# Typed messages: a semaphore per gathered tile in place of one per supertile

### Which function is being tuned?

```python
def _L1_gnn_ref(h, weight, norm, src, dst, rel_type):
    transformed = jnp.einsum('ni,rio->rno', h, weight)
    msg = transformed[rel_type, src] * norm
    out = jax.ops.segment_sum(msg, dst, num_segments=h.shape[0])
    return out
...
x = x + _L1_gnn_ref(xn, L1_gnn_weight, edge_weight1, src, dst, edge_type_16) + _L1_mix_ref(...)[0]
```

### What does the change do?

In place of a semaphore for each slot (`G_in0` to `G_in6`) there is one for each slot and tile (`G_in00` to `G_in63`). Each gather signals its own. In `pe_near` the wait for a gather stands inside the loop over the four tiles, ahead of that tile's product; it waits for 16 where the old one waited for 64. In `pe_far` all four are still waited for ahead of the first product. The stage has two sets of semaphores, near and far, so it holds 42 more of them.

```diff
-        names = ["idx_ready", "hot_made", "hot_ready", "sup_done", "added", "shifted"] + [f"G_in{j}" for j in range(NEAR_SLOTS)]
+        names = ["idx_ready", "hot_made", "hot_ready", "sup_done", "added", "shifted"] + [f"G_in{j}{q}" for j in range(NEAR_SLOTS) for q in range(SUP)]
...
                     for q in range(SUP):
                         pool.indirect_dma_start(G[:, j % n, q, :], None, c.table1,
                                                 bass.IndirectOffsetOnAxis(idx[:, j, q:q + 1], 0)).then_inc(
-                            s[f"G_in{j % n}"], 16)
+                            s[f"G_in{j % n}{q}"], 16)
...
                 pe.wait_ge(sems[0]["hot_ready"], sup + 1)
-                pe.wait_ge(sems[0][f"G_in{j % n}"], (k * (SUPS // n) + j // n + 1) * 16 * SUP)
                 pe.wait_ge(kept, sup + 1)
                 for q in range(SUP):
+                    pe.wait_ge(sems[0][f"G_in{j % n}{q}"], (k * (SUPS // n) + j // n + 1) * 16)
                     last = pe.matmul(near_sums(j), onehot[:, q, :], G[:, j % n, q, :], start=q == 0, stop=q == SUP - 1)
...
                 pe.wait_ge(s["hot_ready"], p * NSUP + sup + 1)
-                pe.wait_ge(s[f"G_in{j % n}"], ((p * NB + k) * (SUPS // n) + j // n + 1) * 16 * SUP)
+                for q in range(SUP):
+                    pe.wait_ge(s[f"G_in{j % n}{q}"], ((p * NB + k) * (SUPS // n) + j // n + 1) * 16)
```

### Where does the old version spend its time?

How to read it: one execution, slowest core, us unless ns; L and a number is a source line. 1 busy time by engine, 2 the same in 40 slices (tenths; PEclk the granted TensorE clock), 3 DMA queues, 4 the chain that set the end, 5 groups by cost and what they waited for, 6 DMA issues and landing times. The chain is left out here.

```text
span 4253.4 us, 86099 instructions
## 1 busy us (share of the span) xinstructions
PE 3713.9 (87%) x22567; PEld 3076.5 (72%) x22567; DVE 2972.3 (70%) x6849; ACT 2104.3 (49%) x4956; POOL 2148.2 (51%) x2102
## 2 busy tenths in 40 slices
PE   7899999999999997899898976666666589999996
PEld 6799999999999996899686433333333478888885
DVE  7699999999999997655433433333332389999998
ACT  3566666666666663677333100000000278888884
POOL 0355555555555550100000777777777177777772
PEclk9899999999999998899999988888887599999997
DMA  4566666666666650100555333333333223233325
GB/s 131 146 178 176 176 176 175 178 176 178 176 176 178 177 170 4 30 20 6 192 181 180 105 105 105 105 105 104 105 104 104 57 62 80 62 78 70 71 52 133
DMA packets 226995, 509.02 MB, mean 120 GB/s; under 512 B 51805, under 2 KB 94299, under 8 KB 220426
## 3 DMA queue, kind: packets, MB, share of 16 engines
q0 software_dynamic: 116736, 313.66, 26.5%
q1 hardware_dynamic: 106389, 187.30, 15.9%
q10 hardware_dynamic: 3679, 5.79, 0.4%
HBM read 434.08 MB, written 72.49 MB: 119 GB/s over the span
## 5 line engine op out<-in xcount | busy, mean ns | idle before, releaser
L357 POOL DMA_INDIRECT big<-table,e_idx x784 | 767.5, 979 | 819.3 <-DVE e_idx L461 352.7
L775 POOL DMA_INDIRECT big<-table,e_idx x784 | 749.4, 956 | 826.4 <-DVE e_idx L866 587.9
L789 PE MATMUL psum<-big,e_near_hot 128*64 128x256 f32 x1568 | 474.0, 449 | 318.9 <-issue 158.5
L2315 POOL DMA_INDIRECT g_S<-gsrc,g_idx x512 | 613.3, 1198 | 191.8 <-issue 160.5
L436 ACT ACTIVATE e_hT_hi<-psum 128x256 fp32r<-128x256 f32 x784 | 300.7, 384 | 553.5 <-PE psum L376 553.1
L789 PEld LDWEIGHTS psum<-big,e_near_hot 128*64 128x64 f32 x1568 | 225.7, 158 | 479.4 <-issue 262.5
L469 DVE TENSOR_TENSOR big<-psum,big 128x512 f32<-128x512 f32 x784 | 539.2, 688 | 36.5 <-PE psum L376 26.7
L825 ACT ACTIVATE e_sums_kept<-psum 64x256 f32<-64x256 f32 x196 | 73.9, 377 | 896.1 <-PE psum L789 896.1
L387 PE MATMUL psum<-e_w_hi,e_hT_hi 128*128 128x256 f32 x1568 | 507.2, 323 | 0.1
L896 DVE TENSOR_TENSOR big<-big,psum 128x128 f32 x196 | 56.5, 288 | 629.7 <-PE psum L802 562.6
L387 PE MATMUL psum<-e_w_hi,e_hT_lo 128*128 128x256 f32 x1568 | 442.2, 282 | 0.0
(11 more groups left out here) (421 smaller groups left out, 8903.5 us busy)
## 6 DMA issues: line engine op xcount, KB each, us to landing
big<-in_attr_t SPq DMA_DIRECT2D x392, 128.0 KB
g_rest<-gpart SPq DMA_DIRECT2D x128, 256.0 KB
big<-table,e_idx POOLq DMA_INDIRECT x1568, 3.4
table<-C SPq DMA_DIRECT2D x26, 896.0 KB
table<-n_rows SPq DMA_DIRECT2D x24, 896.0 KB
experts<-g_region SPq DMA_DIRECT2D x15, 560.0 KB
g_S<-gsrc,g_idx POOLq DMA_INDIRECT x512
table<-big SPq DMA_DIRECT2D x25, 224.0 KB
```

The costliest lines, as they stand in the source:

```text
L357: pool.indirect_dma_start(G[:, j % 2, q, :], None, table, bass.IndirectOffsetOnAxis(idx[:, j, q:q + 1], 0)).then_inc(s[f"G_in{j % 2}{q}"], 16)
L775: pool.indirect_dma_start(G[:, j % n, q, :], None, c.table1, bass.IndirectOffsetOnAxis(idx[:, j, q:q + 1], 0)).then_inc(s[f"G_in{j % n}"], 16)
L789: last = pe.matmul(near_sums(j), onehot[:, q, :], G[:, j % n, q, :], start=q == 0, stop=q == SUP - 1)
L2315: pool.indirect_dma_start(S[:, j, q, :], None, c.gsrc, bass.IndirectOffsetOnAxis(idx[:, j, 0, q:q + 1], 0)).then_inc(w_in[j], 16)
```

### How long did it take before?

| | before |
|---|---|
| median of 3 runs | 4255.75 us (4252.03 to 4259.04) |
| profiled execution | 4255.19 us, span 4253.4 us |
| PE / DVE / ACT / POOL busy | 87% / 70% / 49% / 51% of the span |
| L775, the stage's gathers | 784, 749.4 us busy, 956 ns each |
| L789, the stage's products | 1568 matmuls, 474.0 us busy, 449 ns each |
| granted TensorE clock, whole span | 0.934 |

### Faster or slower?

The kernel needs nearly the same time, 0.18% more.

The change makes the kernel slower: 4265.8 us (4259.0 to 4272.9) against 4258.4 us (4251.8 to 4267.3) for the kernel before, medians of 32 runs each, ratio 1.0018 with a 95% interval of 1.0013 to 1.0024. The first three runs of before had given 4255.75 us. Of the 16.3 us, 3.3 lie ahead of the first gather of the stage, where the two kernels are the same.

The account below looks back on a forecast made before the run. GpSimd's gathers were taken to set the stage's pace; only the last supertile's 2.2 us came off 4255.75 us, giving 4253.6 us, 0.05% less. Predicted 4253.5 us, range 4247 to 4260.

Parts of the forecast that it names:

- GpSimd sets the pace and never stands still for a free buffer: In the changed stage: 784 gathers, one every 1.26 us, with equal gaps of about 0.30 us; seven slots are deep enough.
- TensorE's earlier products only free slots that nobody waits for, so nothing shows for 195 of 196 supertiles: In the gather stream: TensorE begins a supertile up to three gathers earlier, with no effect on time before the last supertile.
- Only the last supertile is on the path: 2.2 us off: At the stage's end: three tiles done before the fourth lands, one remains behind it, 2.91 - 0.73 = 2.2 us saved.
- TensorE's work spread out evenly may shift the clock, mostly to the good: From the last gathers (clock 0.83) to 3340 us (0.50): spread work may shift that point by some us, mostly favourably.
- The slower case: Semaphores and longer loop cost time, or a clock under 0.83 puts TensorE behind the gathers: about 4265 us; chance 0.04.
- the 0.2% that had a chance of 0.88: Whole kernel: time within 0.2% of before, chance 0.88; faster by over 0.2% had 0.08, slower by over 0.2% 0.04.

### Why was the prediction wrong?

**The main cause.** The kernel is 7.4 us slower, and the part of it that every trace with the new timing shows isn't a wait: GpSimd's gathers themselves take longer. VectorE's two one-hot instructions of a supertile (0.36 and 0.42 us, both with two inputs in SBUF) now run more often at the moment at which GpSimd starts a gather. Such a gather is held up until the instruction is over and takes up to 0.27 us longer. 143 gathers in place of 114 are met, with 86 ns in place of 71 ns on average, and 72 in place of 45 take over 1.0 us. The gathers set the pace of the stage, so their stream grew from 986.9 to 992.0 us: +5.1 us. In the traces of the three kernels with the original timing for all or most blocks the stream took 984.3 to 987.9 us, in those of the three with the new timing for all or most blocks 990.0 to 992.0 us; the means are 4.8 us apart. With VectorE's multiplication left out it took 984.0 us with the original and 983.5 us with the new timing.

**The second part** lies behind the stage and is less sure. TensorE's products, spread out with idle time between them, are granted a lower clock (0.65 in the last 100 us of the stream, 0.80 before), and the stretch from the start of the next stage into the router stage took 149.3 us in place of 145.4: +3.9 us. With the wait per tile in the last seventh of the stage alone it took 148.2 us; with the last seventh alone put back to waiting for four tiles, 145.4 us; and with filler matmuls that held the clock at 1.00 there, 143.1 us. Over the eight traces this stretch is longer where its own granted clock is lower: 141.5 us at 0.76, 143.1 at 0.73, 145.4 and 145.5 at 0.72, 145.4 and 148.3 at 0.70, 148.2 and 149.3 at 0.69. So its length goes with its own clock. That the clock at the end of the gathers sets the clock behind them is argued from some of these traces, and the two without the multiplication speak against it.

With the 1.8 us gained behind the last gather the three make +7.2 us (5.1 + 3.9 - 1.8), against 7.4 measured. That agreement is luck: the two traces lie 16.3 us apart, and the sum leaves out the 3.3 us ahead of the first gather and the 5.8 us at the end of the kernel. Against their own medians the same three stretches miss in other kernels: with filler matmuls they give -0.3 us, where the medians are 2.4 us above those of the kernel before, and with the wait per tile and no multiplication -9.0 us, where they are 1.2 us above.

Point by point:

- "GpSimd sets the pace and never stands still for a free buffer" was right. Its gaps are 0.305 us in both kernels.
- "TensorE's earlier products only free slots that nobody waits for, so nothing shows for 195 of 196 supertiles" is the step that failed: the effect on those 195 supertiles was put at nothing, and in the traces it was +5.1 us. The waits were counted, and the duration of the gather itself (0.95 us) was taken as a constant. The row held the hint: minimum and median 942 and 946 ns, but a maximum of 1198 and, on the page, a mean of 956. The 10 ns between mean and median are 7.8 us in 784 gathers that hang on what VectorE does at that moment. And VectorE's one-hot instructions stand in program order behind its additions to the window, which wait for TensorE's transposes (135 waits, 488.8 us, in the 850 us from 2450 to 3300 us after the change): so TensorE's timing does reach the gathers, by way of VectorE.
- "Only the last supertile is on the path: 2.2 us off" was right in kind. It measured 1.7 us up to the end of the products (5.57 us behind the last gather's start in place of 7.29) and 1.8 us up to the next stage. It was less because the last tile alone took 1.11 us and not 0.73: it ran at half clock, which the 2.91 us of the burst did only in part. With the wait per tile in the last seventh alone the last tile ran at full clock, in 0.65 us, and the gain up to the next stage was 2.5 us.
- "TensorE's work spread out evenly may shift the clock, mostly to the good" had the wrong sign. The clock of the stage fell from 0.85 to 0.76. Four tiles back to back were the better pattern for it than single ones with 0.54 us of idle time on average where they waited for a gather. The Trainium skill describes in "TensorE: Matmul & The Clock Gate", section "HAM oscillation — how this bites in real kernels", bursts of products that are shorter than the waits for DMA between them, where the engine is back at its low clock with each burst, and it advises to do all of a tile's products ahead of the wait. The waits of its example are of 3 to 5 us. This case agrees with the direction of it, but its waits are several times those here; that the clock fell with waits of 0.54 us is shown by the traces alone, 0.76 in place of 0.85.
- The slower case named the right total (4265 us) by luck, with one of its reasons: a clock under 0.83 came, but TensorE did not fall behind the gathers (GpSimd waited for it once, 0.3 us), and the lengthening of the gathers is in none of them. The semaphores aren't the cause of the loss in the stream, which was 987.9 and 984.3 us with them, and no loss of their own is shown: with them, but all four waited for, the kernel took 1.0005 (0.9996 to 1.0013) of the time before, and with the wait per tile in the last seventh alone 1.0002 (0.9993 to 1.0011).
- The range ended at 4260 us. It rested on three runs of before with a median of 4255.75, where 32 runs have 4258.4: 2.6 of the 12.3 us between forecast and measurement are that. As a share, 0.18% over the kernel before, the change stayed within the 0.2% that had a chance of 0.88, but it went the other way than forecast.

**What stays open.** The intervals of the single experiments (about 0.09% to either side, 4 us) are as wide as the parts they were to tell apart; the split rests on stretches of one trace each, not on the times. With all four tiles waited for and the new semaphores kept, the kernel's median was still 4.2 us above that of the kernel before (ratio 1.0005, up to 1.0013), though its stream was back. The two kernels without the multiplication lay 3.4 us apart although their streams are equal, and behind the stage the order was reversed (141.5 us with the wait per tile, 148.3 us with the wait for four). How much of the second part is systematic is therefore not settled. In the profiled execution of after the rest from the router stage to the end was 5.8 us longer as well. In four other traces of kernels that scale the messages it was within 2.4 us of before, but in that of the kernel with the wait per tile and no multiplication it was 6.5 us longer. Both kernels wait per tile in all blocks; the third that does, the one with filler matmuls, was 0.2 us longer there. Whether this is scatter of the execution or a third part of the loss is open.

### What carries over to other kernels?

A wait that is split finer helps only where its end is waited for; count who waits for the result, and then ask also what the moved work sets off, on engines that seem to have no part in it. Where an engine sets the pace without ever waiting, its time can still change by the duration of its own instructions: compare mean, median and maximum of the row, and look up what runs on the other engines where it is long. And work of TensorE that nobody waits for took less of the engine in one burst than in pieces here, at a higher clock; whether a stage's last clock also changes the next stage has to be looked up there, in the granted clock of the next stage itself.
